# A graph-attention layer on one core: roots taken up later, entries loaded in pairs, and another order of the first products

## What was changed

Three things change. `fin_norm`, in which VectorE takes up GpSimd's root, moves from slot 4 of quarter 2 (step 43 of the block) to slot 0 of quarter 3 (step 48); the gain moves by one slot, tanh from step 45 to 49, and the scaled sums from 54 to 57. The entries are loaded by one transfer for two row tiles instead of one for each, with half the semaphores. In the prologue ScalarE copies one group of transposes in each of the first three chunks (before: none, one, two), and TensorE places the first group of products after the second transposes instead of after the third, the others as before.

```diff
-    SQUARES_AT, TANH_AT, SCALED_AT = 9, 45, 54
+    SQUARES_AT, TANH_AT, SCALED_AT = 9, 49, 57
...
-        adj_in = [sem(f"adj_in{i}") for i in range(QRING * R)]
+        adj_in = [sem(f"adj_in{i}") for i in range(QRING * R // 2)]
...
         def wait_entries(engine, item):
+
             q = item // R
-            engine.wait_ge(adj_in[item % (QRING * R)], 16 * (q // QRING + 1))
+            engine.wait_ge(adj_in[item // 2 % (QRING * R // 2)], 16 * (q // QRING + 1))
...
-                for r in range(R):
-                    G.dma_start(mask_at(q, r), adj[b * BLK + r * P:b * BLK + (r + 1) * P, k * QW:(k + 1) * QW]
-                                ).then_inc(adj_in[(q * R + r) % (QRING * R)], 16)
+                for r in range(0, R, 2):
+                    G.dma_start(mask_at(q, r, 2).rearrange("p (r c) -> p r c", c=QW),
+                                adj[b * BLK + r * P:b * BLK + (r + 2) * P, k * QW:(k + 1) * QW
+                                    ].rearrange("(r p) c -> p r c", p=P)
+                                ).then_inc(adj_in[(q * R + r) // 2 % (QRING * R // 2)], 16)
...
-                for g in range(max(2 * c - 3, 0), 2 * c - 1):
+                for g in (c,) if c < 3 else range(2 * c - 3, 2 * c - 1):
...
-                if (k, slot) == (2, 4):
+                if (k, slot) == (3, 0):
                     fin_norm(b)
-                if (k, slot) in ((3, 0), (3, 1)):
-                    fin_gain(b, slot)
+                if (k, slot) in ((3, 1), (3, 2)):
+                    fin_gain(b, slot - 1)
...
-                if g >= 2:
-                    pe.wait_ge(ut_sb, g - 1)
-                    for t in range(4 * (g - 2), 4 * (g - 1)):
+                if g == 1 or g > 2:
+
+                    n = max(g - 2, 0)
+                    pe.wait_ge(ut_sb, n + 1)
+                    for t in range(4 * n, 4 * n + 4):
                         last = T.matmul(ab_ps[:, t, :], u_t[:, t * P:(t + 1) * P], avec[:, :],
                                         start=True, stop=True)
```

## The program it belongs to

```python
h = jnp.maximum(_layernorm(x, axis=-1), 0.0)
# in _L0_gnn_ref(h, adj, a):
x_tan = _logmap0(h)                     # arctanh(norm) * h / norm, norm clipped
wh1 = x_tan @ a[:D]
wh2 = x_tan @ a[D:]
e = jax.nn.leaky_relu(wh1 + wh2.T, ALPHA)
scores = jnp.where(adj > 0, e, NEG_INF)
attention = jax.nn.softmax(scores, axis=1)
x_tan_prime = attention @ x_tan
return _proj(_expmap0(x_tan_prime))     # tanh(norm) * v / norm, norm at most 0.999
# the output is x plus this
```

## The kernel as it stood

| what | before |
| --- | --- |
| median of 3 executions | 1232.87 us (1232.54 to 1234.51) |
| profiled execution: its time, its span | 1235.94 us, 1234.1 us |
| TensorE busy | 1190.6 us (96%) |
| VectorE busy | 1124.3 us (91%) |
| ScalarE busy | 1130.0 us (92%) |
| GpSimd busy | 305.3 us (25%) |
| mean granted TensorE clock | 0.997 |

### Its profile

The page is one execution under the profiler, slowest core; times in us unless marked ns, Lnnn a source line. Parts: engine busy times, 40 slices in busy tenths (PEclk is TensorE's granted clock), DMA queues, the critical chain, the costliest instruction groups (busy, mean ns, idle before and its releaser), DMA issues.

```text
span 1234.1 us, 30638 instructions
## 1 busy us (share of the span) xinstructions
PE 1190.6 (96%) x11669; PEld 1174.0 (95%) x11669; DVE 1124.3 (91%) x1842; ACT 1130.0 (92%) x2036; POOL 305.3 (25%) x495
## 2 busy tenths in 40 slices
PE   6878999999999999999999999999999999999996
PEld 6878999999999999999999999999999999999996
DVE  7799999998999999999989899999999999998523
ACT  7698999998999999999989999999999989999995
POOL 3200104222142314214131322314232421413010
PEclk9999999999999999999999999999999999999998
DMA  9954888888979898788989889897989878886321
GB/s 231 213 119 87 142 159 158 165 167 153 175 150 162 150 176 175 144 162 159 165 150 175 155 159 161 159 176 152 166 149 178 167 143 167 157 173 123 52 45 26
DMA packets 198034, 186.55 MB, mean 151 GB/s; under 512 B 138432, under 2 KB 163072, under 8 KB 197888
## 3 DMA queue, kind: packets, MB, share of 16 engines
q0 software_dynamic: 44784, 138.17, 59.3%
q1 hardware_dynamic: 153104, 46.44, 21.2%
HBM read 281.02 MB, written 4.23 MB: 231 GB/s over the span
## 4 chain that ended last, share of the span: by engine, by line
PE 76%; DVE 9%; issue 7%; POOL 4%; ACT 2%; DMA 2%; SPq 0%; DVEq 0%; ACTq 0%; POOLq 0%
PE acc L948 61%; PE mb L933 12%; DVE junk L636 2%; PE acc L887 2%; DVE sc L646 2%; DMA mt<-sc 1%; DVE t_sb L709 1%; DVE s_sb L546 1%; POOL s_sb L369 1%; ACT p_sb L444 1%; POOL fs L379 1%; PE mb L881 1%; POOL fs L378 1%; ACT mb L431 1%; POOL fs L380 1%
## 5 line engine op out<-in xcount | busy, mean ns | idle before, releaser
L948 PE MATMUL acc<-v,p_sb 128*128 128x129 f32 x8192 | 1026.2, 278 | 2.1 <-ACT p_sb L444 1.0
L948 PEld LDWEIGHTS acc<-v,p_sb 128*128 128x128 f32 x8192 | 954.9, 192 | 4.0 <-issue 2.5
L636 DVE CUSTOM_DVE_ANT_0 junk<-s_sb,brow 128x2048 bf16<-128x2048 bf16 x248 | 568.6, 2293 | 0.0
L444 ACT ACTIVATE p_sb<-mb,pbias 128x512 f32<-128x512 f32 x640 | 428.1, 677 | 20.9 <-PE mb L933 18.4
L431 ACT ACTIVATE mb<-a8row,rbias 128x512 f32<-128x512 f32 x640 | 435.7, 681 | 0.0
L444 ACT ACTIVATE p_sb<-t_sb,bias 128x512 f32<-128x512 f32 x384 | 276.1, 719 | 51.8 <-DVE t_sb L709 45.3
L369 POOL DMA_DIRECT2D s_sb<-in_adj_dram x256 | 157.1, 636 | 672.2 <-PE mb L933 376.9
L933 PE MATMUL mb<-diag,s_sb 128*128 128x128 bf16 x3072 | 255.3, 219 | 9.9 <-ACT p_sb L444 4.8
L933 PEld LDWEIGHTS mb<-diag,s_sb 128*128 128x128 bf16 x3072 | 212.9, 98 | 20.8 <-ACT p_sb L444 9.8
L709 DVE SCALAR_TENSOR_TENSOR t_sb<-a8row,nb,mt 128x512 f32<-128x512 f32 x256 | 192.8, 754 | 7.2 <-ACT p_sb L444 7.1
L546 DVE TENSOR_SCALAR s_sb<-s_sb 128x4096 bf16<-128x4096 bf16 x124 | 153.5, 1239 | 0.6 <-DMA s_sb<-in_adj_dram 0.6
(11 more groups left out here) (119 smaller groups left out, 380.1 us busy)
## 6 DMA issues: line engine op xcount, KB each, us to landing
s_sb<-in_adj_dram POOLq DMA_DIRECT2D x256, 512.0 KB, 8.8
v<-in_x_dram SPq DMA_DIRECT2D x8, 512.0 KB, 7.2
a8row<-a_rows_dram SPq DMA_DIRECT2D x16, 256.0 KB, 3.5
ob<-in_x_dram POOLq DMA_DIRECT2D x15, 256.0 KB, 5.6
out_dram<-ob SPq DMA_DIRECT2D x15, 256.0 KB, 2.5
mt<-sc SPq DMA_TRANSPOSE x64, 4.8
xb<-in_x_dram SPq DMA_DIRECT2D x1, 256.0 KB, 3.3
out_dram<-ob SPq DMA_DIRECT2D x2, 128.0 KB, 1.8
```

The costliest lines, as they stand in the source:

```text
L444: nc.scalar.activation(p_sb[:, g % 4, :], source, ACT.Exp, bias=offset).then_inc(exp_ok, 1)
L636: V.tensor_tensor_reduce(product, mask_at(item // R, r), brow[:, k * QW:(k + 1) * QW], 1.0, -1.0, ALU.mult, ALU.max, pm[:, r, k:k + 1]).th ...
L948: last = T.matmul(acc[:, c:c + DV], p_sb[:, g % 4, r * P:(r + 1) * P], v[:, col_of(g), :], start=(j == 0 and r % 2 == 0), stop=True, skip_ ...
```

## Measured

The edit saved 0.55% of the run time.

| what | before | after |
| --- | --- | --- |
| median | 1232.99 us (1232.31 to 1236.91, 7 executions) | 1227.93 us (1223.81 to 1229.14, 7 executions) |
| ratio of after to before | | 0.9945, 95% interval 0.9929 to 0.9961 |
| profiled execution: time, span | 1235.94 us, 1234.1 us | 1226.21 us, 1224.4 us |
| TensorE, VectorE, ScalarE busy | 1190.6, 1124.3, 1130.0 us | 1187.5, 1126.9, 1137.4 us |
| GpSimd busy | 305.3 us | 284.3 us |

The medians lie 5.1 us apart. The ratio, applied to the median before, is 6.8 us. The kernel became faster, by 1.6 times (medians) to 2.1 times (ratio) the 3.2 us that were forecast.

The account below looks back on a forecast made before the run. From about 105 us on TensorE was taken to set the pace, so only the start and its stalls in the blocks could give time: 1232.9 us less 3.2 (1.6 start, 1.6 blocks, 0 pairs) is 1229.7 us, range 1227.5 to 1232.5.

Parts of the forecast that it names:

- the blocks' term: TensorE's stalls behind VectorE's 14 waits for GpSimd's root: about 2.1 us lost in all, taking up the root later saves 1.6 us.
- The start: Prologue: first products at 10.6 us, second at about 14, chain of transposes and products ending some 1.7 us earlier; 1.6 us less.
- The pairs: Entries loaded for two row tiles at once: masks already wait for two items, GpSimd has half the issues, each longer; 0.
- The way to the other side: Scaled sums at steps 57 to 60 delay GpSimd's add and next load; masks wait 0.2 us a block; 1236 us; slower 0.08.

## Afterwards

### Why the prediction was wrong

The forecast was 3.2 us less (1229.7 us, range 1227.5 to 1232.5). The measured median of 1227.93 us lies inside the range near its lower end, but the change is 5.1 us by the medians and 6.8 us by the ratio of 0.9945, 1.6 and 2.1 times the forecast. Run again later, beside the kernel before on one chip, the whole change was 10.3 us faster (1233.49 to 1223.22 us). The direction was right, and one term of the sum was far too small.

**The main cause.** The gain comes from removing VectorE's wait for GpSimd's root. Before, VectorE stood 2.6 us in each of 14 blocks (36.7 us in all) and was behind for the rest of the block. TensorE lost 11.7 us in the 14 blocks from the start of block 1 to that of block 15: they took 986.48 us, against 974.77 where nothing was lost. With the later taking up of the root alone, on an otherwise unchanged kernel, the wait was gone, TensorE lost nothing in the blocks, and the time fell from 1233.74 to 1224.76 us. With GpSimd's root cut from 14 operations to 6 and its taking up left where it was, the wait fell to 8.0 us and the time to 1227.37 us. With only the prologue's order changed, the wait stayed at 35.1 us and the loss at 10.8. So it is the wait that costs, not the place of the pieces in the programs.

**The step that failed: the size of the blocks' term.** The prediction held that VectorE is not the bottleneck, so that only what TensorE loses behind the wait counts. That is right. But it read this loss as TensorE's idle time in ten-microsecond stretches that it took to lie right after each wait, 2.1 us in all, and put it at 1.6 us. The profiled execution before lost 11.7 us in the blocks, and that after 3.0 us, so between these two the term was 8.7 us. Between the medians it was smaller, some 4 us (5.1 less about 1 for the start), and about 9 us in the later comparison: too small a forecast in each case. Three things were wrong in it:

- *Stretches that were not behind the waits.* The two stretches printed with the profile before begin at 422.90 and 632.80 us, 1.5 and 3.1 us before the root is taken up (424.38 and 635.90 us). Fourteen stretches at their distance of 69.97 us sum to 2.0 us of idle time, but the blocks took 70.5 us each, so the later stretches end before the loss. Fourteen begun where the root is taken up sum to 3.2 us.
- *Losses without an idle mark.* The ends of matmuls are modelled in the profile, and a stop of 0.3 us disappears in TensorE's busy time. In one block the spacing of two masking groups was 2.80 us instead of 2.51 twice, with no idle time shown. The number of matmuls told it: 9488 in 950 us before, against 9611 with the later root alone, at 4048 per 400 us worth 12.2 us. The same table gives only 6.3 us of idle time for the matmuls. Its column of weight loads would have told nearly all: busy 933.3 us before, 944.5 us with the later root alone, 11.2 us apart.
- *Losses far behind the wait.* Only 4.8 us were lost within a few steps of the wait. At the end of the block 3.4 us were lost, and 3.2 us at the start of the next, 21 and 27 us after the wait in the block that was looked at. VectorE was busy 910 of 950 us in the blocks, so it makes up 2.6 us slowly. In that block ScalarE's exponentials waited 2.15 and 0.90 us for VectorE's scores at the first two places. At the third TensorE's first products waited for VectorE to take the sums of the finished block: it began on them 0.26 us before the masking group there, and 0.69 us before it after the change.

**The start was right.** The forecast had the first products at 10.6 us, the second at about 14, and 1.6 us less. They came at 10.61 and 13.91 us. In the pair of profiled executions VectorE's operation at the end of the chain began 1.39 us earlier (51.10 to 49.71 us) and the first masking products 1.05 us earlier (93.98 to 92.93 us). With this part alone the first masking products began at 92.27 us, 1.7 us earlier than in the profiled execution before, and the median fell by 0.9 us (1233.74 to 1232.82, ratio 0.999, 0.998 to 1.0). Over all eight profiled executions those with the new start are 1.5 us ahead at this point. So the term was right, or a little too large.

**The pairs: zero in the sum, right for the whole change, for a reason that the forecast did not see.** It said that entries loaded in pairs are off the path, since GpSimd has half the issues, each longer. Alone they are not: they took 3.4 us off (1230.31 us). GpSimd's spans for the entries summed to 97.5 us instead of 157.1, the wait for the root shrank from 36.7 to 30.4 us, and TensorE lost 5.3 us instead of 11.7. That the first led to the others fits the order of GpSimd's program but is argued and not shown. Once the root is taken up later, this is worth nothing: the whole change took 1223.22 us, and the change without the pairs 1223.03 us on the same chip. The parts alone gave 9.0, 3.4 and 0.9 us, and the whole 10.3 us beside the change without the pairs (1233.49 to 1223.22). They don't add, since the first two win back parts of the same loss of 11.7 us.

**The way to the other side** (late entries, about 0.2 us a block, 1236 us) did not come as forecast, but its mechanism exists. In the profiled execution of the whole change VectorE waited 5.5 us for entries and TensorE lost 3.0 us; in another, of the later comparison, it waited 0.5 us and lost nothing. It does not take the pairs: the kernel with the later root and the other start but without them, in an execution of 1229.44 us, waited 8.9 us for entries and lost 6.5 us. This goes with the spread of the whole change, 1223.81 to 1229.14 us in the first comparison and 1223.09 to 1226.02 in the later one. One execution of the later root alone took 1232.51 us, and no profile shows why. Why the entries land late in some executions and not in others was not tried and stays open.

### What to carry to other kernels

When a pacing engine looks 99% busy, count its instructions in equal stretches, or take the spacing of one repeated group, and compare with the shortest spacing in the trace, before you price a wait: its idle time showed 6.3 us where about 12 were lost, and the busy time of its weight loads 11.2. A wait on an engine that is over 90% busy costs the pacing engine long after it, so sum over the whole period of the schedule and not over the stretch behind the wait. If two parts of a change attack the same loss, its size caps their sum.

### What the runs showed of the hardware

A small operation of GpSimd took ten times longer beside VectorE's row maximum. In the kernel with the pairs alone, where VectorE (first row) took a row maximum and then waited, GpSimd's rows were:

```profile
698.92 2.28 DVE L638 CUSTOM_DVE_ANT_0 junk<-s_sb,brow 128x2048 bf16<-128x2048 bf16 x1
699.14 2.12 POOL L381 TENSOR_TENSOR fs<-fs 128x4 f32<-128x4 f32 x1
...
702.01 0.20 POOL L383 TENSOR_TENSOR fs<-fs 128x4 f32<-128x4 f32 x1
702.29 0.20 POOL L380 TENSOR_TENSOR fs<-fs 128x4 f32<-128x4 f32 x1
...
704.74 0.17 DVE L751 TENSOR_SCALAR fs<-fs 128x4 f32<-128x4 f32 x1 [2.86 <-POOL fs L384]
```

The operation that began during the row maximum took 2.12 us and ended with it, at 701.26 against 701.20 us. While VectorE stood still the same kind took 0.20 us. So a root that VectorE asks for later is made more slowly, beside VectorE's work: in the kernel with the later root alone, the root's 14 operations have a mean of 779 ns, against 560 before, where VectorE stood still for the last of them. The Trainium skill, in "SBUF — State Buffer", section "SBUF: two separate sides", says that VectorE and GpSimd share a pair of ports under an exclusive lock, that a VectorE operation with two inputs in SBUF takes it against a GpSimd one that reads SBUF, and that "the other fully blocks". The rows above agree: 2.12 us beside the row maximum, 0.20 us without.

The output's store changed too. It took a median of 12.2 to 12.6 us to land in the kernels with the later root, against 2.5 to 2.6 us in all others, so the later root is the cause and not the pairs. Nothing waits long for it, and no run tells what it shares its way with.
